# A fifth width, 504 columns, for TensorE's program, and another order of products at the start of a pass

### Which function is being tuned?

```python
x = x + xattn(layernorm(x), ctx_512, W_k, b_k, gamma, beta)
# the experts, on layernorm(x):
h = ragged_dot(x_rep_sort, w1, group_sizes)            # (rows, 1024) x (1024, 3584)
h = silu(h) * ragged_dot(x_rep_sort, w3, group_sizes)
out_sort = ragged_dot(h, w2, group_sizes)              # (rows, 3584) x (3584, 1024)
out = einsum('tkd,tk->td', out_rep, topk_w)
x = x + out
```

### What was edited?

`WIDTHS` gets the value 504, so that slots of 497 to 504 columns run with 504 and not with 512; the choice by halving has one more level for 496 and 504. At the start of a group, accumulators 0 and 1 get all three products of the first step one after the other, then 3 and 2 their first products, then 3 and 2 the other two. Before, all four had their first product, and then each its other two. The step numbers that the three `ready` calls wait for are worked out by arithmetic, in place of tests; the numbers are the same.

```diff
+assert [3 * i - (3 * i >> 3) for i in range(GROUPS)] == [3 * i - (i > SHORT) for i in range(GROUPS)]
...
-WIDTHS = (496, 512, 528, 544)
+WIDTHS = (496, 504, 512, 528, 544)
...
-                t0 = s * STEPS + p * PAIRS
+                at = s * STEPS + p * PAIRS + ((i3 * 11 + 2) >> 2)
+                ready(at)
                 with pe.If(i3 == 0):
-                    ready(t0)
-                    for d in FIRST:
+                    for d in FIRST[:2]:
+                        pair_free(d)
+                        part_of(0, d, wh, wh, begin=True)
+                        rest(0, d)
+                    for d in FIRST[2:]:
                         pair_free(d)
                         part_of(0, d, wh, wh, begin=True)
                 with pe.Else():
-                    with pe.If(i3 > SHORT):
-                        ready(t0 + i3 * 3 - 1)
-                    with pe.Else():
-                        ready(t0 + i3 * 3)
-                    for d in FIRST:
+                    for d in FIRST[:2]:
+                        products(0, d)
+                    for d in FIRST[2:]:
                         part_of(0, d, wh, wh)
-                for d in FIRST:
+                for d in FIRST[2:]:
                     rest(0, d)
-                with pe.If(i3 > SHORT):
-                    ready(t0 + i3 * 3)
-                with pe.Else():
-                    ready(t0 + i3 * 3 + 1)
+                ready(at + 1)
                 for d in LAST:
                     products(1, d)
                 with pe.If(i3 != SHORT):
-                    with pe.If(i3 > SHORT):
-                        ready(t0 + i3 * 3 + 1)
-                    with pe.Else():
-                        ready(t0 + i3 * 3 + 2)
+                    ready(at + 2)
                     for d in LAST:
                         products(2, d)
                     pe.nop()
```

### What does the profiler show before the change?

One profiled execution on the slowest core, in us unless ns is written; L12 is line 12 of the kernel. 1 busy time (PEld: TensorE's weight loads), 2 busy tenths in 40 slices (PEclk: granted clock), 3 DMA queues, 4 the chain that ended last, 5 costly groups with the idle time before them and its releaser, 6 DMA issues.

```text
span 7585.8 us, 144634 instructions
## 1 busy us (share of the span) xinstructions
PE 7325.8 (97%) x45405; PEld 6552.6 (86%) x45406; DVE 5056.1 (67%) x8039; ACT 2893.4 (38%) x4883; POOL 944.3 (12%) x1347
## 2 busy tenths in 40 slices
PE   8968999999999999999999999999999999999998
PEld 4547887888889999888779999988878999999998
DVE  6767776677666665577666775577666666567655
ACT  2314334433443334333443334433353334433343
POOL 2331010100110010100111001100111001110011
PEclk9879999999999999999999999999999999999999
DMA  3323446544664446544564446644565445644465
GB/s 119 108 97 133 162 170 207 184 165 167 203 194 143 150 147 198 168 153 157 189 200 158 151 146 198 177 152 156 179 202 166 151 146 185 189 147 145 152 199 166
DMA packets 684160, 1247.58 MB, mean 164 GB/s; under 512 B 50561, under 2 KB 286481, under 8 KB 683921
## 3 DMA queue, kind: packets, MB, share of 16 engines
q1 hardware_dynamic: 584240, 935.24, 37.3%
q0 software_dynamic: 99680, 310.10, 12.5%
HBM read 841.86 MB, written 405.38 MB: 164 GB/s over the span
## 4 chain that ended last, share of the span: by engine, by line
PE 88%; issue 2%; DVE 1%; ACT 1%; DMA 1%; DVEq 0%; POOL 0%; SPq 0%; ACTq 0%; POOLq 0%
PE pair L1776 59%; PE pair L1814 28%; DMA raw<-hd 1%; DVE wl L1373 1%; ACT sums L1129 1%; PE pair L1895 0%; DVE sums L1642 0%; PE pair L1913 0%; ACT wh L1129 0%; DVE sil L1376 0%; DVE xl L1373 0%; DMA part<-x_rows,id_g 0%; SPq L1064 0%; DVE hid L1642 0%; POOL out_x L2031 0%
## 5 line engine op out<-in xcount | busy, mean ns | idle before, releaser
L1776 PE MATMUL pair<-xh,wh 128*128 128x272 f32 (+2 forms) x9408 | 2501.6, 320 | 45.6 <-issue 19.4
L1776 PE MATMUL pair<-xh,wl 128*128 128x272 f32 (+2 forms) x9408 | 2505.7, 321 | 1.6 <-issue 1.6
L1776 PE MATMUL pair<-xl,wh 128*128 128x272 f32 (+2 forms) x9408 | 2504.3, 320 | 0.0
L1373 DVE TENSOR_TENSOR wl<-raw,wh 128x512 fp32r<-128x512 f32 (+1 forms) x1875 | 1275.2, 700 | 938.9 <-ACT wh L1129 937.6
L1776 PEld LDWEIGHTS pair<-xh,wh 128*128 128x128 f32 x9408 | 1562.7, 189 | 171.4 <-issue 38.0
L1776 PEld LDWEIGHTS pair<-xh,wl 128*128 128x128 f32 x9408 | 1561.0, 189 | 129.3 <-issue 1.9
L1776 PEld LDWEIGHTS pair<-xl,wh 128*128 128x128 f32 x9408 | 1557.9, 189 | 124.3
L1129 ACT ACTIVATE wh<-raw 128x512 fp32r<-128x512 f32 (+1 forms) x1875 | 1148.2, 635 | 1342.6 <-PE pair L1776 652.0
L1814 PE MATMUL pair<-wl,wh 128*128 128x272 f32 (+2 forms) x4704 | 1253.2, 320 | 3.9 <-issue 3.9
L1814 PE MATMUL pair<-wh,wl 128*128 128x272 f32 (+2 forms) x4704 | 1252.9, 320 | 0.3 <-issue 0.3
L1814 PE MATMUL pair<-wh 128*128 128x272 f32 (+2 forms) x4704 | 1148.1, 325 | 48.6 <-DVE wl L1373 19.9
(11 more groups left out here) (258 smaller groups left out, 5501.5 us busy)
## 6 DMA issues: line engine op xcount, KB each, us to landing
raw<-in_L_ffn_w SPq DMA_DIRECT2D x226, 1024.0 KB, 7.2
raw<-hd SPq DMA_DIRECT2D x720, 272.0 KB, 3.6
hd<-hid SPq DMA_DIRECT2D x112, 1088.0 KB, 4.4
hd<-sil SPq DMA_DIRECT2D x112, 816.0 KB, 6.8
raw<-w2s SPq DMA_DIRECT2D x256, 256.0 KB, 3.3
w2v<-in_L_ffn_w POOLq DMA_DIRECT2D x113, 512.0 KB, 3.5
xg<-in_L_ffn_w POOLq DMA_DIRECT2D x113, 512.0 KB, 4.8
w2s<-w2v POOLq DMA_DIRECT2D x112, 512.0 KB, 5.2
```

What stands on the lines that cost most here:

```text
L1373: return V.tensor_tensor(out, a, b, ALU.subtract)
L1776: mm = pe.matmul(to[:, c, 0:hi - lo], entry(w, e)[:, ks], x[:, e, k, lo:hi], start=begin and k == 0 and i == 0, stop=k == KH - 1 and i == ...
```

### How fast was the old version?

| | before |
|---|---|
| median of 3 runs | 7591.11 us |
| the profiled execution's own time | 7587.3 us |
| its span | 7585.8 us |
| PE busy | 7325.8 us (97%), 45405 instructions |
| DVE busy | 5056.1 us (67%) |
| ACT busy | 2893.4 us (38%) |
| chain that ended last | PE 88%, issue 2%, DVE 1%, ACT 1%, DMA 1% |
| idle before L1776 xh,wh / L1814 wh | 45.6 us / 48.6 us |
| mean granted clock of TensorE | 0.982 |

### What happened to the run time?

The edit cost 0.51% of the run time.

The change made the kernel slower: 7634.44 us (median of 5 runs, 7621.48 to 7644.68) against 7589.6 us (5 runs, 7582.43 to 7594.91), a ratio of 1.0051 with a 95% interval of 1.004 to 1.0063. The forecast was 7554 us.

The account below looks back on a forecast made before the run. TensorE, busy 97% of the span, was taken to set the end. From 7591.1 us, 27 for the width and 10 for the order gave 7554 us, range 7536 to 7577.

Parts of the forecast that it names:

- What bounds the kernel: Whole span: TensorE is busy 97% of it and sets the end, which follows wherever its program gets shorter.
- Which slots gain: Two slots run at 512 columns: scatters of 1.02 and 1.03 MB suggest about 498 and 503 rows, so both probably gain.
- The price of eight columns: Both stages: half the step from 496 to 512, 12.3 + 2.9, some 15 us a slot; 27 us taken for two.
- The order of products: Down products: accumulators 3 and 2 asked for about 0.9 us later; about 10 of 16.2 us of ScalarE waits go.
- the waits for the split of the weights: TensorE's wait for the split of the weights: claimed to stay, no gain counted.
- The sum of the gains: Whole kernel: 27 us from the width and 10 from the order, 37 us gained.
- the further tests: Third test at 496 and 504 columns: lies behind queued products, costs nothing.
- its strongest way to the other side: Fifth copy of both bodies lengthens TensorE's program: 76 us more, 7630 us in all; slower given 0.03.
- 0.15 us at each of 504 jumps: Jumps into a body, 63 per slot in eight slots: each 0.15 us dearer in the longer program, 76 us.

### Why was the prediction wrong?

- **What bounds the kernel.** It said that TensorE sets the end, and that the end follows TensorE's program. That held, and in a sense that was not meant: the time that TensorE waited for its own code went to the end.
- **Which slots gain.** It read from the bytes of two scatters that both slots of 512 columns hold at most 504. Right: the trace after has 1,568 first-stage matmuls of each kind (high by high, high by low, low by high) at 504 columns, two slots, and none at 512.
- **The price of eight columns.** It halved the step from 496 to 512 columns and got 15 us for a slot, of which it took 27 for both. The first stage of a slot takes 548.8 us at 512 columns and 542.8 at 504, 6 us less, and the passes of its second stage give 1.8 us, not 2.9. Between two kernels with the new order and programs of the same length, one with bodies for 512 columns and one with bodies for 504 in their place, the narrower width is worth 11 us for both slots by the medians (7561.67 against 7550.65) and 14 by the ratios to before (0.9959 and 0.9941, whose intervals overlap): about half of the forecast. The step of the halving was wrong: more of the price lies between 496 and 504 columns (524 to 543 us) than between 504 and 512.
- **The order of products.** It counted 10 of 16.2 us of waits as gained. With the order and its arithmetic alone, at the four widths of before, the kernel took 7561.67 us against 7595.41, 34 us less (ratio 0.9944 to 0.9973). The waits on ScalarE in the second stage fell from 16.2 to 2.2 us, so the mechanism was right and the term too small. From the first matmul of a pass to the start of the thirteenth, summed over the 56 passes, the trace before has 170.1 us and the trace of the order alone 133.5: 37 us, where the waits on ScalarE fell by 14. The row of waits does not list the rest. In one pass of the kernel before with 496 columns, the four first products, each of which had a wait of its own, took 1.17 us from the start of the first to the start of the fifth, where four take 0.89 later on:

```profile
2041.92 1.33 PE L1814 MATMUL pair<-wh 128*128 128x496 f32 x4 [1.13 <-DVE wl L1373]
...
2043.09 0.39 PE L1814 MATMUL pair<-wl,wh 128*128 128x496 f32 x1
```

  The forecast took the row of waits for the whole cost of a pass's start. Part of the gain came back, as the waits for the split of the weights, which it said would stay, grew from 19.9 to 26.5 us. No run separates the order from the arithmetic; the waits put down to "issue" were 34.4 us before and 32.5 with the order alone.
- **The sum of the gains.** Without the 512-column bodies the changed kernel took 7550.65 us against 7595.41, 45 us less, where the forecast had 37, and inside its range. That is luck in part: the width gave about half of its term, and the order three times its own.
- **The length of the program.** This is the step that failed, and the main cause of the outcome. The forecast put the further tests at nothing and had no term for the longer program, which it named only as its strongest way to the other side, with 7,630 us; that this lies near the measured 7,634 is luck, as the price came about in another way. The loop over the slots grew from 1,903 to 2,181 instructions of TensorE. Without the 512-column bodies (the matmuls written out for that width), which no slot runs, the same matmuls took 7550.65 us (ratio 0.9941) where the changed kernel had 7634.44 (1.0051): 1.1%, or 84 us, for code that is never executed. The reverse held too: a dead copy of two bodies in the kernel before cost 121 us. A block of 147 matmuls that never runs, laid between the two stages, cost 46 us without a further body.
- **How it costs.** The forecast thought of 0.15 us at each of 504 jumps. The trace shows something else: most of TensorE's tests (its compare-and-branch instructions) still take 0.2 us, and 25 in place of 12 take 2 to 7 us. They lie where a slot or a stage begins, or one unit or group behind that; further on in the loops over units and groups they are short. TensorE's tests over 0.9 us add up to about 109 us after and 46 without the 512-column bodies, 63 us more, where the spans of the two traces differ by 81 us. The slots over 512 columns, which pass two levels of tests in both kernels, hold 33 of these 63 (42.7 against 9.6), so in these slots the third level is not the cause. Besides, the same matmuls are busy 14.5 us longer (7302.4 against 7287.9). This fits the clock: its mean granted value is 0.977 against 0.982, which at half clock (1.2 of 2.4 GHz) is 2 x 0.023 x 7624 = 351 us against 2 x 0.018 x 7543 = 272, 79 us more at the lower level, worth at most 40 us where TensorE had work. That the clock is all of the 14.5 us is not shown. The granted clock is low around an idle stretch: in the kernel after, the 20 us before TensorE restarts at the second slot, 1430 to 1450, have 3.13 us of matmuls and a granted clock of 0.67, a mean of the two levels, and full clock is back from 1470 us:

```profile
1430.00:1450.00 20.00, 3.13 (x23) 0.67 0.52 118
1450.00:1470.00 20.00, 20.00 (x83) 0.90 0.00 1
1470.00:1500.00 30.00, 30.00 (x136) 1.00 0.48 169
```

  Without the 512-column bodies TensorE works through the same 20 us, and full clock is back from 1450 us:

```profile
1430.00:1450.00 20.00, 20.00 (x83) 0.91 0.47 104
1450.00:1480.00 30.00, 30.00 (x136) 1.00 0.49 170
```

  The columns are the stretch, its length, the matmuls' busy time and number, the granted clock, the share of the DMA engines and GB/s.

The Trainium skill, in Runtime: NRT & Kernel Launch, section Instruction fetch mechanics, says that TensorE's instruction memory holds 2,048 instructions, is refilled in blocks of 16 KiB, and that a taken jump waits for a load if its target lies outside the current window of two blocks. The traces agree with the block (1.08 MB in 66 packets) and with the waiting jump (5.5 us where another takes 0.2). They differ on the window: in the kernel without 512-column bodies the slot loop's jump back over 1,887 instructions, more than seven blocks, took 0.21 us at the second to fifth slots. Nor is 2,048 the length that a loop may have here: at 1,995 instructions, with the fifth width in the second stage alone, there were 61 packets of code and a ratio of 1.0014; at 1,903, in the kernel before, there were 35.

Left open: where between 1,903 and 1,995 the loads begin, and whether it depends on where the loop starts in a block; and why the same length cost 46 us as a block between the stages and 84 us as bodies between which the jumps go. The number of bodies and the third level of tests can have a part in the second, and no run separated these. Of the 26 us by which the traces of the changed kernel and of the one with the block differ, 21 lie in the two slots of 496 columns; the two of 504, which pass the third level as well, are no slower than with the block.

### What carries over to other kernels?

Count the instructions of the whole loop, not of the path that is taken, before adding a specialised body; here two unused bodies cost 84 us, and the specialised ones gained 11 to 14. The signs in a profile are waits put down to "issue" (nothing that the profile shows) at the start of a loop or stage, a few tests of several us among many of 0.2, and more packets on an instruction queue. Where the new body makes an old one unused, take the old one out: this alone turned +0.5% into -0.6%. It is unused with the row counts of this input; a slot of 505 to 512 columns would then run at 528, in two parts.

### What did the runs show of the hardware that was not expected?

- Code that is never executed, inside the loop over the slots, cost 46, 84 and 121 us in 7,600.
- The kernel before already had a part of these waits: with 35 packets of code, at the sixth, seventh and eighth slot its slot loop's test took 3.2 to 3.6 us. In the kernel without 512-column bodies it is the same (3.3 to 3.5 us).
- A step of 8 columns does not cost the same everywhere: from 496 to 504 columns 2,352 matmuls take 17 us more (526.14 to 542.80), from 504 to 512 6 us (to 548.78). One stage at 504 columns took less, 537.56 us, in the kernel without 512-column bodies.
- The idle rows before an instruction understate a start with several waits: the listed waits on ScalarE were 16.2 us in all, and 37 us were gained at the starts of the passes by the new order.
